# Values ahead of the turned probabilities in each step of an attention pipeline

### What does this kernel compute?

```
x = x + xattn0(ctx, ctx, layernorm(x))            # one head, 120 keys
x = x + mixed_heads(layernorm(x))                 # 16 heads of 8, weights mixed from 4 experts
x = x + xattn1(layernorm(x), ctx, mask)           # 16 heads of 8, 120 keys, masked
x = x + moe(layernorm(x))                         # 8 experts, top 2 of them per token

# inside each 16-head attention, for batch b and head h:
weights = softmax(q @ k.T / sqrt(8))              # 128 x 128, or 128 x 120
out     = weights @ v                             # then all heads side by side @ Wo
```

### Which lines change?

On PE, the values of the unit three back are issued ahead of the turning of the unit two back and of the first task. On ScalarE, the eviction of psO (oa) is issued ahead of the copy of psT and of the first task's eviction. No instruction is added, removed or resized, and all waits stay as they are.

```diff
@@ ScalarE, cycle(G)
                     end = ending(k, 1, G)
                     if end is not None:
                         transposed_out(*end)
-                    now = unit(k - 2, G)
-                    if now is not None:
-                        copy_transposed(*now)
-                    first_task(G, k)
                     end = ending(k, -1, G)
                     if end is not None:
                         w, g, b = end
                         act.wait_ge(pv_p, num(w, g, 2 * b + 1) + 1)
                         nc.scalar.activation(oa[:], psO[:, 0:2 * P].rearrange("p (a t) -> p a t", a=2),
                                              ACT.Copy).then_inc(oa_s, 1)
+                    now = unit(k - 2, G)
+                    if now is not None:
+                        copy_transposed(*now)
+                    first_task(G, k)
                     now = unit(k, G)
                     if now is not None:
                         probabilities(*now)
@@ TensorE, cycle(G)
+                    now = unit(k - 3, G)
+                    if now is not None:
+                        values(*now)
                     now = unit(k - 2, G)
                     if now is not None:
                         transpose_probs(*now)
                     first_task(G, k)
-                    now = unit(k - 3, G)
-                    if now is not None:
-                        values(*now)
                     end = ending(k, 1, G)
                     if end is not None:
                         output(*end)
```

### What does the profiler show before the change?

One profiled execution on the slowest core, in us unless ns is written; L12 is line 12 of the kernel. 1 busy time (PEld: TensorE's weight loads), 2 busy tenths in 40 slices (PEclk: granted clock), 3 DMA queues, 4 the chain that ended last, 5 costly groups with the idle time before them and its releaser, 6 DMA issues.

```text
span 1667.6 us, 35646 instructions
## 1 busy us (share of the span) xinstructions
PE 1461.9 (88%) x11835; PEld 997.9 (60%) x11835; DVE 1159.8 (70%) x3397; ACT 1106.1 (66%) x2975; POOL 692.0 (41%) x1202
## 2 busy tenths in 40 slices
PE   3486899989999999999999999999999774399998
PEld 2254565656565666666565666656565443399997
DVE  1454779898988989898988889888877452033333
ACT  1144787878877878878788778777777351155554
POOL 2113234444453444454544534444443423055555
PEclk9997999999999999999999999989999686699999
DMA  3000000000000000000000000000000004688774
GB/s 80 13 7 13 13 8 13 20 14 20 14 27 11 25 12 26 8 26 14 20 21 13 27 13 26 8 20 2 20 20 8 14 14 153 214 247 238 232 229 130
DMA packets 65813, 84.71 MB, mean 51 GB/s; under 512 B 18251, under 2 KB 35335, under 8 KB 65633
## 3 DMA queue, kind: packets, MB, share of 16 engines
q1 hardware_dynamic: 58720, 69.69, 14.2%
q0 software_dynamic: 6912, 12.75, 2.2%
HBM read 61.95 MB, written 24.10 MB: 52 GB/s over the span
## 4 chain that ended last, share of the span: by engine, by line
PE 61%; ACT 15%; DVE 14%; issue 5%; SPq 3%; POOL 2%; DMA 0%; DVEq 0%; POOLq 0%; ACTq 0%
PE psS L1218 24%; PE psA L1218 14%; PE psT L1455 10%; ACT pt L746 5%; PE psO L1218 4%; PE psX L1218 4%; DVE nm L1066 4%; DVE wc L1149 2%; PE psX L1489 2%; ACT pr L759 1%; PE psX L1246 1%; ACT pa L839 1%; DVE wc L1145 1%; ACT kev L799 1%; ACT pr L755 1%
## 5 line engine op out<-in xcount | busy, mean ns | idle before, releaser
L746 ACT ACTIVATE pt<-psT 128x1024 f32<-128x1024 f32 (+1 forms) x256 | 263.5, 1029 | 207.3 <-PE psT L1455 206.6
L1066 DVE TENSOR_REDUCE nm<-psS 128x4 f32<-128x512 f32 (+1 forms) x512 | 341.5, 667 | 81.4 <-PE psS L1218 78.7
L1218 PE MATMUL psS<-km,qg 32*128 32x512 f32 (+1 forms) x1024 | 297.2, 657 | 7.2 <-DVE sd L1071 7.2
L759 ACT ACTIVATE pr<-psS,nm 128x128 f32<-128x128 f32 (+1 forms) x1024 | 290.1, 381 | 0.0
L1455 PE MATMUL psT<-ident,pr 128*128 128x128 f32 (+1 forms) x2048 | 279.4, 282 | 0.0
L1455 PEld LDWEIGHTS psT<-ident,pr 128*128 128x128 f32 (+1 forms) x2048 | 242.1, 144 | 11.1 <-issue 8.1
L555 POOL TENSOR_TENSOR minus<-zerot,mv 128x1 f32<-128x1 f32 x128 | 34.6, 270 | 471.9 <-DVE mv L928 471.9
L689 POOL DMA_INDIRECT out_x<-res,where x120 | 116.5, 971 | 160.0 <-DVE res L1210 113.5
L755 ACT ACTIVATE pr<-sd 128x512 f32<-128x512 f32 (+1 forms) x256 | 159.4, 623 | 30.6 <-DVE sd L1071 30.5
L1071 DVE TENSOR_TENSOR sd<-psS,nm 128x512 f32<-128x512 f32 (+1 forms) x256 | 172.6, 674 | 8.8
L1218 PE MATMUL psO<-pt,vz 128*32 128x128 f32 (+1 forms) x4096 | 170.2, 285 | 0.3 <-ACT pt L746 0.3
(11 more groups left out here) (225 smaller groups left out, 2698.3 us busy)
## 6 DMA issues: line engine op xcount, KB each, us to landing
we<-in_experts SPq DMA_DIRECT2D x120, 257.0 KB, 3.4
rw<-sorted_rows SPq DMA_DIRECT2D x60, 260.0 KB, 2.8
sorted_rows<-empty SPq DMA_DIRECT2D x29, 260.0 KB, 2.4
X<-in_x SPq DMA_DIRECT2D x16, 256.0 KB, 2.8
ctx_in<-in_ctx SPq DMA_DIRECT2D x16, 240.0 KB, 3.0
msk_in<-in_mask SPq DMA_DIRECT2D x16, 240.0 KB, 2.7
out_x<-res,where POOLq DMA_INDIRECT x120
sorted_rows<-RW,dest POOLq DMA_INDIRECT x64, 2.6
```

The source lines that it names most:

```text
L746: nc.scalar.activation(pt[n % 2][0:nk], psT[0:nk].rearrange("p a (h t) -> p (a h) t", t=P), ACT.Copy).then_inc(pt_s, 1)
L759: last = nc.scalar.activation(pr[n % 2][:, 4 + r, 0:nk], score_bank(w, n, 1)[:, r * P0[w]:r * P0[w] + nk], ACT.Exp, bias=nm[w][:, n // 2, ...
L1066: nc.vector.tensor_reduce(m, src, AX_X, ALU.max, negate=True).then_inc(nm_s, 1)
L1218: return nc.tensor.matmul(out, lhsT, rhs, start=start, stop=stop, **kw)
```

### How fast was the old version?

| | before |
|---|---|
| median of 3 runs | 1666.91 us (1666.75 to 1672.57) |
| profiled execution: its time / its span | 1669.4 us / 1667.6 us |
| PE busy | 1461.9 us, 88% |
| VectorE (DVE) busy | 1159.8 us, 70% |
| ScalarE (ACT) busy | 1106.1 us, 66% |
| mean granted TensorE clock | 0.949 of full speed |
| 700 to 800 us: PE / DVE / ACT busy | 96.56 / 87.22 / 81.55 us |
| copies of the turned probabilities (L746), each | 1029 ns, 256 of them |
| ScalarE idle ahead of these copies | 207.3 us, 206.6 of it for PE's turning (L1455) |

### What happened to the run time?

The edit cost 5.8% of the run time.

| | before | after |
|---|---|---|
| median | 1667.68 us (1666.75 to 1672.57, 4 runs) | 1765.53 us (1760.70 to 1771.73, 4 runs) |
| ratio | | 1.0583, 95% interval 1.0538 to 1.0627 |
| span of the profiled execution | 1667.6 us | 1758.9 us |
| one cycle of 16 steps, mean of 12 full ones | 76.85 us | 83.91 us |
| end of the last turning, from the span's start | 1358.6 us | 1448.7 us |

What follows compares the result with a forecast made beforehand. PE was taken as the limit in the layer stages, its second tasks waiting for ScalarE. Six steps at 0.57 and four at 0.3 us made 4.6 a cycle, less 0.3, times 16: 69 us; forecast 1,733 us, range 1,700 to 1,757.

Steps and rivals of the forecast that it cites:

- Its own sum: Layer stages: 4.6 us a cycle, some 0.3 of it absorbed, then 16 x 4.3 = 69 us.
- Each step whose wait binds loses 0.57 us: Steps 1, 2, 3, 5, 6, 7: the turning ends 0.57 us later, 1.56 us to the second task stay.
- Four steps at an estimated 0.3 us: Steps 9, 10, 12, 14: PE has some slack or ScalarE is behind, so each loses an estimated 0.3 us.
- 0.3 us is absorbed where PE waits for VectorE.: Of 4.6 us lost a cycle, some 0.3 falls where PE waits for VectorE anyway.
- A fourth term: Layer stages: each task runs for 16 groups, so 16 x 4.3 = 69 us.
- The way to the other side: VectorE and ScalarE catch up, later waits vanish; about 1,665 us; chance within 0.5% 0.05, faster by over 0.5% 0.03.
- The eviction of psO ahead of the copy: On ScalarE, hidden under the turning; probabilities come about 0.4 us earlier, but PE doesn't wait for them at the turning.

### Why the time went up, and the prediction with it

**Main cause: the values had been cover for a wait.** In ten of the sixteen steps PE's second task can't start until ScalarE has copied the turned probabilities (1.02 us) and evicted the first task (0.2 to 1.1 us). Before, PE had the values to do in that time. Now they delay the turning, and the time from the start of the copy to the second task stays: 1.56 us before, 1.57 after in the step that was followed, while PE's idle time in it went from 0.17 to 0.94 us. Ahead of the ten second tasks together PE idles 9.3 instead of 2.3 us a cycle, and these ten steps hold 6.05 of the 7.05 us that a cycle lost. With the new order in eight of them alone, those steps lost 5.24 us a cycle and the kernel took 1764.2 us; with it in four steps without such a wait alone, it took 1669.9 us, a ratio of 0.9993 (0.9959 to 1.0027). The order of PE's instructions did it: with PE's half of the change alone the kernel took 1761.9 us.

**The direction and the mechanism of the prediction were right; the time was not.** It said 1733 us with a range of 1700 to 1757, and 1765.5 was measured. (Its own sum, 69 us on top of the kernel before, gives 1736 us; the 3 us less have no term.) The step that failed is its sum, 4.3 us a cycle against 7.05 measured, in three terms:

- *"Each step whose wait binds loses 0.57 us", the length of the values.* It is 0.72. The values are 128*32 matmuls and what stands around them is 128*128. PE starts the values 0.09 us later behind the transposes than it started the turning there, and the turning behind the values takes 1.09 us instead of 1.04. Both prices had been in the covered stretch before; there the output behind the values took 0.49 us, and it takes 0.39 now. With the first task moved between values and turning, the task took 1.14 instead of 1.04 us and the turning was back to 1.04. So the slower start goes with the place next to the values, whatever stands there. The Trainium skill states in "TensorEngine Tiling (Array Packing)", section Key Properties, that changing the tiling mode drains TensorE; these times agree with that. The six steps taken at 0.57 us (1, 2, 3, 5, 6, 7) lost 3.98 instead of 3.42 us.
- *"Four steps at an estimated 0.3 us", for PE's slack or a ScalarE that is behind.* They lost 0.72, 0.39, 0.61 and 0.35: 2.07 instead of 1.2 us. In steps 9 and 12 there was hardly any slack. In step 9 PE already idled 0.26 us before its second task, so the wait bound and the full length was lost; in step 12 it didn't idle in 11 of 12 cycles, and idles 0.79 us now. In steps 10 and 14 ScalarE was behind, as the prediction had it: its copy had started 0.14 and 0.31 us after the turning's end and now starts 0.04 us after it, and the losses came near 0.3. Step 5, taken at 0.57, is of this kind too: 0.54 us, with a copy that had been 0.20 us late.
- *"0.3 us is absorbed where PE waits for VectorE."* That much was: PE waited 0.15 us less for VectorE in the scores of step 1, which lost 0.56 us, and 0.14 us less for the heads' result `att` in step 12. But the prediction took VectorE for an engine that gives time back and not for one that can lose it. The six steps outside the ten together lost 1.0 us a cycle, mainly step 13 with 0.60. Just ahead of it a VectorE instruction of the routing, `rk` (0.22 us), now ran into GpSimd's work and took 2.62 us, in 11 of 12 cycles, and the scores of step 14 waited 0.44 us for VectorE (under 0.1 before). With the new order in eleven of the sixteen steps, step 13 among them, `rk` wasn't held up, and step 13 lost 0.19 us.

A fourth term had the other sign: 16 full cycles were charged, and 7.05 us times 16 would be 113 us. The twelve middle cycles cost 84.6 us, the filling and draining ones only 6.7 more. At 4.3 us a cycle the forecast would have been lower still with the right factor.

The way to the other side that the prediction named, later steps in which the waits for ScalarE and VectorE vanish and pay the loss back, was real in steps 1, 5, 10, 12 and 14, but gave back only part of 0.72 us in each.

**The eviction of psO ahead of the copy** was rightly said to be hidden: ScalarE's copy starts 0.03 to 0.04 us after the turning's end in 15 of 16 steps of the changed kernel. It even gave something back. With ScalarE's order left as before, PE waited 0.16 us for that eviction in step 9 of every cycle, and the step lost 0.95 instead of 0.72 us.

**The clock** is not the cause. Over the whole profiled spans (1 - granted clock) x length is 85 us before and 86 us after, at 0.949 and 0.951. In the twelve middle cycles it is 1.14 us a cycle before and 1.57 after, so at most 0.4 of the 7.05 us there; it varies from cycle to cycle within one run, and no run isolated it. In other orders it was more: with the new order in the five steps that have no such wait it rose from 1.14 to 2.98 us a cycle, of 2.41 us that a cycle lost.

**What stays open.** How the delayed steps move VectorE and GpSimd into each other's way was seen in the traces, not tested by moving GpSimd's work. With the new order in eight of the ten steps alone, such a collision fell on step 14, and steps 14 and 15, whose order was the old one, lost 1.9 us a cycle by it and by the clock; so that kernel's total, 1764.2 us, is near the whole loss for two reasons.

### What carries over to other kernels?

Before moving a block of work within an engine's queue, ask which wait it covers: look at the time between the event that starts the other engine's part and the instruction that needs it, and see what the engine does meanwhile. A short remaining idle time (0.07 to 0.60 us in eight of the ten steps here) at the end of such a stretch doesn't mean slack, it means that everything in the stretch is cover and that taking any of it out costs its full length, with the slower start next to it. What lowers the price is another engine that was late anyway, as ScalarE was by 0.14 to 0.31 us in three steps. And a shift of half a microsecond can bring two other engines into each other's way: read losses by step, not by the total. Here 22 us from that collision and the lower clock beside it, with the new order in five steps that have no such wait, looked exactly like five sixteenths of the 98 us, as if the values' new place cost the same everywhere.

### What did the hardware show that was not expected?

**VectorE behind GpSimd.** A VectorE instruction of 0.22 us (two inputs in SBUF) started during GpSimd's indirect DMA instruction and ended 0.09 us after the two masking instructions behind it (1.94 us). Of four multiplications `wc` by a scalar one took 2.78 to 2.83 instead of 0.41 us in the same way, so that the four took 3.8 to 4.0 instead of 1.40 us. Each hit cost VectorE 2.4 us. It hung on a tenth of a microsecond: the instructions that were held had started 0.34 to 0.50 us after GpSimd's second indirect DMA instruction, and those that started up to 0.30 us after it took their usual time. In the kernel before it hit `wc` in 2 of 12 cycles and `rk` in none; in the changed kernel `rk` in 11; in four of the six other orders `wc` in 11 of 12. The Trainium skill states in "SBUF — State Buffer", section SBUF: two separate sides, that the two engines share a pair of ports as an exclusive lock, taken by VectorE's instructions with two SBUF inputs or in a two-port mode, and that the other one fully blocks. The ends of these instructions agree; here one wait reached over three GpSimd instructions in a row.

**The clock.** In every kernel the granted clock fell to 0.50, which is the level of 1.2 GHz, for some us in some cycles, nearly always in steps 15 and 0. Windows of the changed kernel (busy us of PE, PEld, DVE, ACT and POOL; granted clock; DMA share; GB/s):

```profile
937.00:939.00 2.00, 1.08 (x10) 1.06 (x10) 1.92 (x7) 2.00 (x6) 1.72 (x4) 1.00 0.01 4
939.00:941.00 2.00, 2.00 (x23) 0.78 (x23) 1.97 (x4) 0.42 (x2) 1.38 (x3) 0.94 0.00 0
941.00:943.00 2.00, 2.00 (x13) 1.85 (x10) 1.93 (x6) 0.00 (x0) 0.00 (x0) 0.50 0.00 0
```

PE was busy for only 1.08 of the 2 us from 937 us on, then fully busy, and the clock fell after that; the turning at 941.00 took 1.97 us. Each kernel that had a longer wait of PE in step 14 or 15 also lost more by the clock, up to 3.27 us a cycle against 1.14 before; but the changed kernel, whose wait in step 14 went from 0.32 to 0.94 us, lost only 1.57, so the tie is loose.
